# Transformer block with adaptive layer norm: output weights loaded by ScalarE's queue and gated in four pieces, and VectorE's sum of probabilities moved to the end of an odd step

### What does this kernel compute?

```python
mod = (silu(c) @ wmod).reshape(4, 6, 1, -1)
sa, ca, ga, sb, cb, gb = (mod[:, k] for k in range(6))
ga, gb = sign(ga) * maximum(abs(ga), 0.25), sign(gb) * maximum(abs(gb), 0.25)
h = layernorm(x) * (1 + ca) + sa
q, k, v = split(h @ W_qkv.T)                  # q and k are rotated (rope)
p = softmax(causal(q @ k.T / sqrt(32)))       # per batch and head
x = x + ga * ((p @ v) @ W_o.T)
h = layernorm(x) * (1 + cb) + sb
x = x + gb * moe(h)                           # top 2 of 16 experts, silu, two layers
```

### Which lines change?

The four 256 KB pieces of W_o are issued by ScalarE at steps L+2 to L+5, with the row `ga` ahead of the first, and the two further rows at L+7. GpSimd gates the four pieces at L+7, L+8, L+9 and L+11, the first after all four have landed. SyncE issues none of these any more. VectorE's sum of an odd step's probabilities stood at the head of the next step's program and stands now behind the second maximum of its own step. Between the two places lie only the scaling of the output and the rope, so the order differs only at odd steps with a projection: 4 of the 24 steps of 15 groups, 60 in all. There the sum now comes ahead of the rope.

```diff
-GATE_OUT = {step + 8 + n: (b, n) for step, b in LOAD_MOD2.items() for n in range(2)}
+LOAD_W_OUT = {step + 2 + n: (b, n) for step, b in LOAD_MOD2.items() for n in range(G)}
+LOAD_MOD_ROWS = {step + 7: b for step, b in LOAD_MOD2.items()}
+GATE_OUT = {step + at: (b, n) for step, b in LOAD_MOD2.items() for n, at in enumerate((7, 8, 9, 11))}
...
-                    def load_mod2(b):
-                        if b:
-                            sp.wait_ge(h2_ready, b * NT)
-                            sp.wait_ge(o_ps, b * NT)
-                            sp.wait_ge(x1_out, 16 * b * NT)
-                        else:
-                            sp.wait_ge(mod_out, 64)
-                            sp.wait_ge(w_split, G)
-                        sp.dma_start(w_out[:, :, :], w_o_t).then_inc(w_out_in, 16)
-                        sp.dma_start(x1[:, 1, :], mod_dram[GA, b:b + 1, :].to_broadcast([P, D])).then_inc(gate_in, 16)
-                        for k, row in ((MB_S, SB), (MB_C, CB)):
-                            sp.dma_start(mod_b[:, k, :], mod_dram[row, b:b + 1, :].to_broadcast([P, D]))\
-                                .then_inc(mod2_in, 16)
...
-                        if step in LOAD_MOD2:
-                            load_mod2(LOAD_MOD2[step])
...
+                    def load_w_out(b, g):
+                        if g == 0:
+                            if b:
+                                act.wait_ge(h2_ready, b * NT)
+                                act.wait_ge(o_ps, b * NT)
+                                act.wait_ge(x1_out, 16 * b * NT)
+                            else:
+                                act.wait_ge(mod_out, 64)
+                                act.wait_ge(w_split, G)
+                            act.dma_start(x1[:, 1, :], mod_dram[GA, b:b + 1, :].to_broadcast([P, D])).then_inc(gate_in, 16)
+                        act.dma_start(w_out[:, g, :], w_o_t[:, g, :]).then_inc(w_out_in, 16)
+
+                    def load_mod_rows(b):
+                        for k, row in ((MB_S, SB), (MB_C, CB)):
+                            act.dma_start(mod_b[:, k, :], mod_dram[row, b:b + 1, :].to_broadcast([P, D]))\
+                                .then_inc(mod2_in, 16)
...
+                        if step in LOAD_W_OUT:
+                            load_w_out(*LOAD_W_OUT[step])
+                        if step in LOAD_MOD_ROWS:
+                            load_mod_rows(LOAD_MOD_ROWS[step])
                         if step in NORM_C:
                             first_norm(*NORM_C[step])
...
-                        if 0 <= step - 1 < STEPS * GROUPS and SUMS[(step - 1) % STEPS] and step % 2 == 0:
-                            sum_probs(step - 1)
                         if step in SCORE:
                             maximum(SCORE[step][0], SCORE[step][1])
...
                         if step in SCORE:
                             maximum(SCORE[step][0], SCORE[step][1] + 1)
+                        if 0 <= step < STEPS * GROUPS and SUMS[step % STEPS] and step % 2:
+                            sum_probs(step)
                         if step in DEN:
                             scale_output(*DEN[step])
...
-                            pool.wait_ge(w_out_in, 16 * (b + 1))
-                        part = w_out[:, 2 * n:2 * n + 2, :]
-                        nc.gpsimd.tensor_tensor(part, part, x1[:, 1:2, :].to_broadcast([P, 2, D]), ALU.mult)\
+                            pool.wait_ge(w_out_in, 16 * G * (b + 1))
+                        nc.gpsimd.tensor_tensor(w_out[:, n, :], w_out[:, n, :], x1[:, 1, :], ALU.mult)\
                             .then_inc(w_out_gated, 1)
```

More of the change, by code:

```diff
@@ L358, in load_residual @@
                         if t == 1:
-                            sp.wait_ge(w_out_gated, 2 * (b + 1))
+                            sp.wait_ge(w_out_gated, G * (b + 1))
                         sp.dma_start(x1[:, u % 2, :], x_tiles[u, :, :]).then_inc(res_in[u % 2], 16)
@@ L578, in out_projection @@
                         if t == 0:
-                            pe.wait_ge(w_out_gated, 2 * (b + 1))
+                            pe.wait_ge(w_out_gated, G * (b + 1))
                         if groups[0] == 0:
```

### What does the profiler show before the change?

One profiled execution on the slowest core, in us unless ns is written; L12 is line 12 of the kernel. 1 busy time (PEld: TensorE's weight loads), 2 busy tenths in 40 slices (PEclk: granted clock), 3 DMA queues, 4 the chain that ended last, 5 costly groups with the idle time before them and its releaser, 6 DMA issues. The chain is left out here.

```text
span 1671.2 us, 27857 instructions
## 1 busy us (share of the span) xinstructions
PE 1420.8 (85%) x8713; PEld 1008.6 (60%) x8713; DVE 1241.8 (74%) x2928; ACT 834.2 (50%) x1414; POOL 758.3 (45%) x675
## 2 busy tenths in 40 slices
PE   5679998899899879989988998999883999999900
PEld 3556665566566556656655565665341899999800
DVE  3577877687777768777776877788768677777778
ACT  4324647534454654345566434455523566666622
POOL 2245445342435534334544433355434677777500
PEclk9799999999999999999999999999995899999955
DMA  6544443534344463424435452433654455445389
GB/s 214 169 158 152 133 138 96 164 114 158 101 123 128 114 167 114 151 89 131 123 106 172 113 159 83 139 95 114 242 179 158 153 176 184 159 146 168 120 316 375
DMA packets 128370, 254.56 MB, mean 152 GB/s; under 512 B 15600, under 2 KB 67312, under 8 KB 127744
## 3 DMA queue, kind: packets, MB, share of 16 engines
q1 hardware_dynamic: 104192, 184.46, 35.8%
q0 software_dynamic: 13792, 47.72, 8.4%
q10 hardware_dynamic: 10272, 20.97, 3.5%
HBM read 167.34 MB, written 85.75 MB: 151 GB/s over the span
## 5 line engine op out<-in xcount | busy, mean ns | idle before, releaser
L688 ACT ACTIVATE probs<-ring 128x1024 f32<-128x1024 f32 (+3 forms) x384 | 310.3, 811 | 186.6 <-PE ring L542 117.2
L507 PE MATMUL ring<-stack_t 96*128 96x512 f32 (+3 forms) x768 | 297.7, 412 | 23.6 <-DMA stack_t<-stack_dram 13.1
L1149 POOL TENSOR_TENSOR rope_a<-rope_a,rope_b 128x256 f32<-128x256 f32 x128 | 127.7, 997 | 341.7 <-DVE rope_b L921 341.6
L485 PE MATMUL ring<-w_parts,h_hi 128*128 128x384 f32 x1024 | 273.3, 348 | 9.2 <-DVE neg_max L848 4.0
L851 DVE CUSTOM_DVE_ANT_0 ring<-ring,later_b 128x384 f32<-128x384 f32 (+3 forms) x512 | 247.1, 497 | 22.6 <-PE ring L507 21.6
L507 PEld LDWEIGHTS ring<-stack_t 96*128 96x128 f32 x768 | 143.0, 194 | 173.1 <-issue 67.8
L1135 POOL TENSOR_TENSOR prob_sum<-prob_sum,probs 128x1024 f32<-128x1024 f32 (+3 forms) x128 | 229.9, 1796 | 22.9 <-ACT probs L688 22.0
L536 PE MATMUL ring<-stack_t 128*128 128x512 f32 (+3 forms) x768 | 213.2, 360 | 22.7 <-ACT probs L688 12.4
L485 PEld LDWEIGHTS ring<-w_parts,h_hi 128*128 128x128 f32 x1024 | 189.6, 195 | 17.4 <-issue 12.3
L848 DVE TENSOR_REDUCE neg_max<-ring 128x1 f32<-128x512 f32 x256 | 175.0, 683 | 12.1 <-PE ring L507 11.1
L485 PE MATMUL ring<-w_parts,h_lo 128*128 128x384 f32 x512 | 175.9, 344 | 0.0
(11 more groups left out here) (192 smaller groups left out, 2431.9 us busy)
## 6 DMA issues: line engine op xcount, KB each, us to landing
stack_t<-stack_dram SPq DMA_DIRECT2D x384, 128.0 KB, 3.3
stack_dram<-parts SPq DMA_DIRECT2D x64, 512.0 KB, 2.6
w_parts<-w_dram SPq DMA_DIRECT2D x24, 768.0 KB, 7.7
w_sb<-y_dram SPq DMA_DIRECT2D x32, 512.0 KB, 7.0
w_sb<-w SPq DMA_DIRECT2D x22, 512.0 KB, 6.3
x_in<-x SPq DMA_DIRECT2D x32, 256.0 KB, 3.7
x<-x SPq DMA_DIRECT2D x32, 256.0 KB, 3.5
x_dram<-x SPq DMA_DIRECT2D x32, 256.0 KB, 2.9
```

The source lines that it names most:

```text
L485: mm = nc.tensor.matmul(ring[:, BANK[use], 0:384], lhs[:, c, cols], rhs[:, c, :], start=(k == 0), stop=(k == len(products) - 1))
L507: nc.tensor.matmul(ring[:, BANK[use], 0:width], stack_t[0:MROW, i % 2, 0, h, qt * P:qt * P + P], stack_t[0:MROW, i % 2, 1, h, kc * 512:kc ...
L688: nc.scalar.activation(probs[:, step % PROBS, :, q0:QC], ring[:, bank:bank + 2, q0:QC], ACT.Exp)\
L1149: nc.gpsimd.tensor_tensor(rope_a[:, t % 2, :], rope_a[:, t % 2, :], rope_b[:, :], ALU.add)\
```

### What were the times without the change?

| | us |
|---|---|
| median of 3 runs | 1674.82 (1670.08 to 1675.14) |
| profiled execution | 1672.97, its span 1671.2 |
| busy TensorE (PE) | 1420.8 (85% of the span) |
| busy VectorE (DVE) | 1241.8 (74%) |
| busy ScalarE (ACT) | 834.2 (50%) |
| busy GpSimd (POOL) | 758.3 (45%) |

### Did it help?

The kernel needs nearly the same time, 0.38% less.

| | before | changed |
|---|---|---|
| median, us | 1670.00 (9 runs, 1663.63 to 1675.14) | 1664.57 (9 runs, 1659.70 to 1666.39) |
| ratio, 95% interval | | 0.9962 (0.9948 to 0.9977) |
| profiled execution, its span, us | 1672.97, 1671.2 | 1664.53, 1662.6 |

The changed kernel is 0.38% faster, some 6 us.

A forecast was written before the change was run, and what follows sets the result against it. TensorE was taken as the busiest engine, stopping only where a chain through other engines is late. The terms summed as 1674.8 - 7 - 5 + 2, about 1665 us, range 1656 to 1673.

The forecast's parts named there:

- ScalarE's issues: 28 issues added to ScalarE's program, 10 us of a half-idle engine at 0.36 us each; 2 us counted on the path.
- The step on the loads: First three batches: with 1.75 MB out of SyncE's queue the x tile lands in time, nearly all 7.7 us return: -7 us.
- Gating in four pieces is off the path: GpSimd's gating of W_o in four pieces costs nothing on the path, since the output projection comes later.
- The term of VectorE's sum: At 60 steps the sum mostly fits VectorE's wait before the rope; ScalarE's 11.7 us wait halves: -5 us.
- the risk of the change: ScalarE's issues delay exponentials; a late rope grows TensorE's 28.0 us wait by a third: 1682 us; slower 0.09.

### Why the time was forecast well and its parts were not

The forecast was 1665 us and faster; 1664.57 us came, ratio 0.9962 (0.9948 to 0.9977). The sum was -7 us for the loads moved to ScalarE's queue, -5 us for VectorE's sum of probabilities moved to the end of its step, and +2 us for ScalarE's issues. Measured one by one, the loads and the gating alone made the kernel slower, ratio 1.0028 (1.0009 to 1.0046), about 5 us, and the sum's move alone made it faster, ratio 0.9933 (0.9908 to 0.9957), about 11 us. Against -5 (the loads and the issues) and -5 these are errors of 10 us and 6 us of opposite sign, which left the gain 4 us smaller than forecast (6 us for 10). The time came nearer than that because the median of before was 1670.0 us over all nine runs and 1674.8 in the first three. That the total came out is luck.

**The main cause** of the measured gain is the new place of VectorE's sum, ahead of the rope in idle time of VectorE and no longer beside GpSimd's sum of the rope: 11 us with the sum moved alone (7 to 15 by the interval), of which the moved loads took back 5 (2 to 8).

**The step on the loads failed.** It said that an x tile, which stood behind 1.75 MB in SyncE's queue, would land in time and that nearly all of TensorE's 7.7 us of waiting behind it would come back. The first half is right: VectorE's waits for x tiles fell from 14.8 to 2.9 us, and the three in question are gone. The second half is wrong, because the transfers only moved. Two rows of 256 KB each, now issued seven steps later, met the pieces of the stack (the transposed parts of q, k and v that come back from DRAM), whose last one then landed 6.3 to 8.4 us after its issue instead of 3.4 to 3.5, and TensorE waited 4.1, 2.3 and 2.7 us for it in the three batches. With these two rows issued 19 steps earlier the ratio to before was 0.9908 (0.9877 to 0.9939) instead of 0.9962, and in each of the three batches the stretch of 13 steps around the loads took some 41 us instead of 44 to 47. The step counted the bytes taken from ahead of one transfer and not those put beside the next. The Trainium skill says (DMA: Bandwidth & Descriptors, section Issuing engines are not separate DMA queues) that transfers started by different engines run on the same 16 DMA engines and interleave. The trace agrees: the stack's pieces in SyncE's queue slowed about twofold while ScalarE's queue was at work.

The step also priced a wait by its length alone. In batch 0 TensorE waited 4.1 us, and its granted clock fell to half (1.2 of 2.4 GHz) for 6.8 us, most of them after the wait. With the wait gone the stretch ran at full clock and was 6.5 us shorter, of which 2.7 us came from the same matmuls being busy for less time. In the kernel before, too, these three stretches had a clock of 0.93 of full in the mean; they took 46.7 to 48.6 us each there.

**"Gating in four pieces is off the path" failed** in the last batch. There SyncE sends the experts' weights at the same time; W_o, which had stood ahead of them in the one queue and landed in 5.8 us, now shared the transfer engines with them and landed in 10. GpSimd waited 7.4 us for it, and its fourth piece came behind another sum in GpSimd's order; TensorE waited 8.0 us. With W_o of that batch issued eight steps earlier this wait fell to 3.2 us, and with the fourth piece gated one step earlier as well it was gone. The time of the whole kernel does not confirm what the fourth piece was worth: ratio 0.9903 (0.9868 to 0.9939) without this last edit and 0.9935 (0.9910 to 0.9960) with it.

**The term of VectorE's sum was mis-sized**, 5 us for 11, and one of its two reasons was wrong. That VectorE's wait for v, ahead of the rope, holds the sum is right: that wait fell from 141.5 to 85.8 us. ScalarE's wait for the sum, of which half was to go, stayed at 11.7 us to the tenth, and had no reason to shrink: its seven waits are for the sum of step 3 of a group, which the change did not move. Missed was, first, that the old place started the sum together with GpSimd's sum of the rope, which then took 1461 ns instead of 749, and that TensorE's transposes wait for this one: 28.0 us before, 22.6 with the sum moved alone. The prediction had this wait as the risk of the change, and it was a source of its gain. Missed was, second, that the order also changed in the last batch, where the old place put one sum beside GpSimd's multiplication of W_o: it took 2.55 us instead of 0.84 with the sum moved alone, TensorE stood 4.4 us for it instead of 2.1, and the stretch was 3.1 us longer (28.2 us for 25.1). With the loads moved alone that sum took 0.41 us as well, since W_o had not landed yet: this part of the gain is there only as long as the loads stay where they were.

That the overlap of the two sums is not the whole cause shows in a kernel with the sum of the steps with a projection moved the other way, behind the next maximum: the same faster rope sum and the same shorter wait of TensorE, yet no gain, ratio 1.0018 (1.0000 to 1.0035), since ScalarE then waited 24.7 us for the sum and TensorE 12.1 us for a bank instead of 2.7. How the 11 us divide between the faster rope sum, the free place in VectorE's wait and the last batch stays open.

The Trainium skill has the rule for the overlap (SBUF — State Buffer, section Who interferes with whom): a VectorE instruction with two SBUF inputs and a GpSimd instruction that reads SBUF contend for one port pair, and the second one blocks until the first is done. The trace agrees nearly: a rope sum that started 0.16 us after a sum of VectorE ended 0.59 us after that one's end where that one took 1.21 us, and 0.60 us after it where it took 0.42; alone it took 0.72 to 0.74 us in the changed kernel.

ScalarE's 28 issues took 0.33 to 0.61 us each in the trace; no run here separates what they cost on the path.

### What carries over to other kernels?

A transfer taken out of a full queue still uses the transfer engines: before moving one, list what lands in the stretch that it moves to, and what waits for that. A wait of TensorE can cost more than its length: look at the granted clock behind it. An instruction moved within one engine's program is worth most where it fills an idle wait and stops running beside an instruction of another engine that it slows; read the durations of the same instruction at different times, the slow ones tell which neighbour to part. Look for every place where the order of a program changed, not only the one that was meant: here three steps of the last group were among them. A total that comes out right proves no term of the sum; each half of a change should be timed alone.

### What did the runs show of the hardware?

GpSimd's addition of 128 x 256 elements took 0.72 to 0.74 us in the changed kernel, where no sum of VectorE ran beside it for long, and up to 1.72 us before, when VectorE's addition of two tiles in SBUF had begun ahead of it: almost as if it had not started until that one ended. It holds the other way round too: VectorE's sum of 128 x 256 elements that began 0.08 us after GpSimd's multiplication of W_o took 2.55 us, and ended 0.29 us after that one. VectorE's sums took 1064 ns in the mean in the changed kernel and 976 before. 50 of the 128 instead of 45 now meet a sum of GpSimd, of the other steps, and these take 1505 ns instead of 1349; the rest take 782 and 774. The change pays all the same.

TensorE's granted clock fell to half (1.2 GHz) during or right behind its waits of 4.1, 2.3 and 2.7 us in the changed kernel, for 6.8, 3.4 and 6.8 us; with these waits under 1 us it stayed at full in the same steps.

While both queues were full, 1168 to 1174 us in the changed kernel, SyncE's moved 1.54 MB, mostly in packets of 4 KB, and ScalarE's 0.90 MB in packets of 2 KB: a second queue gets a share at once, but not half of the bytes.
